# A six-block transformer decoder: block E projects its queries and scores them with the context's keys, in place of products of Wq and keys worked out ahead; all values times Wo ahead

## The chip, the cores and the metric

The kernel runs on the 8 cores of one Trainium2 chip. Each core works on 2 of the 16 sequences of the batch, 64 tokens each, so on 128 tokens of width 256. The cores do not exchange anything. The metric is the device time of the slowest core in microseconds. The median of 3 runs before the change is 148.21 us (148.13 to 148.26).

## What is computed

The reference is a decoder of two layers with three residual blocks each. The kernel calls the blocks A to F.

```
x = x + attention(layernorm(x))                 # A, 16 heads of 16
x = x + cross_attention(layernorm(x), ctx)      # B, 32 heads of 8, rotary
x = x + mixture(layernorm(x))                   # C
x = x + attention(layernorm(x))                 # D, 16 heads of 128, products with Wo
x = x + cross_attention(layernorm(x), ctx)      # E, 16 query heads, 8 key/value heads of 128
x = x + experts(layernorm(x))                   # F, 16 experts and a shared part
```

Block E is what changes:

```
q = (text_hidden @ Wq).reshape(B, T_text, 16, 128)       # text_hidden: 256 wide
k = (vision_tokens @ Wk).reshape(B, T_vis, 8, 128)       # vision_tokens: 128 wide
v = (vision_tokens @ Wv).reshape(B, T_vis, 8, 128)
k, v = repeat(k, 2), repeat(v, 2)                        # two query heads per key head
attn = softmax(mask(q @ k.T / sqrt(128)))
out = (attn @ v) @ Wo                                    # Wo: 2048 x 256
```

The context does not depend on x, so keys and values, and every product of them with weights alone, can be worked out before x reaches block E.

## The kernel before

All weights are float32. Each is loaded from memory once, on the queue of SyncE, in the order of use, into three large regions of SBUF ("low", "mid", "own") that are used over again: a load waits until the last reader of what it overwrites is done. TensorE (PE) accumulates in 8 banks of PSUM, 512 columns each. ScalarE (ACT) and VectorE (DVE) copy results out of the banks and do the softmax; GpSimd (POOL) works out the low parts of weights that are split into two float32r parts. All engines run lists written out by hand, and semaphores tie them together. PE executes its list in that order, so an operation that has to wait keeps everything behind it waiting.

Block D runs over 4 groups of 4 heads. For each group PE projects queries (bank 2), keys (bank 3) and values (bank 6 or 7), each as 8 products of 128x128 (`project_d`); scores them (`scores_d`, 8 products of 64 columns); sums the probabilities over the columns (`column_sums_d`, bank 5), since this block uses the probabilities transposed; and multiplies the scaled values with Wo (`output_d`, 12 products of float32r). DVE copies the keys, scales the values of the group before by the column sums, splits them, and then works the softmax of its own group (lines 1512 to 1534). `scores_d` of a group waits for the queries and keys to be copied; `column_sums_d` waits for the probabilities (`d_pd`).

Block E before: the scores of head h are normed x times (Wq_h k_h^T). The bracket, called a unit here, depends on the context alone. A unit (`unit_e`) is 4 products of 128x128 for one group of 4 heads and one half of x's width; there are 8, spread over blocks C (0 to 3) and D (4 to 7). Likewise values times Wo (`values_by_wo_e`), one piece for each of 8 key heads, 4 products of 64x256: pieces 0 to 5 are in and behind D, pieces 6 and 7 between the softmax steps of E. Behind the layer norm of E PE adds the mask (4 products into the banks of the scores), then scores all four groups (`scores_e`, 4 products with 256 columns each), and then alternates between transposes of the probabilities (`probs_e`) and products with the values times Wo (`output_e`). ACT copies each unit and each piece out of its bank, and takes the exponentials.

The F block is prepared in the meantime: ACT rounds its hidden weights into `f_parts` (`round_hidden`), POOL works out the rest (`hidden_rest`). `f_parts` lies over the region "low", so its three buffers come free with the weights there (`f_parts_free`).

Of the kernel before, what the change touches and what calls it, by code (L numbers as in the profile page):

```python
# [25 lines left out]
P = 128  # L26
B, S, D = 16, 64, 256
CORES = 8
NB = B // CORES
# [47 lines left out]
_place("mid", (GROUPS_D - 1) * GROUP * 1024, [("e_k", KV_E * P), ("e_g0", GROUP * D), ("e_g1", GROUP * D), ("e_v", KV_E * P)])  # L77
E_LATE = [("e_g2", GROUP * D), ("e_g3", GROUP * D)] + [(f"e{g}", GROUP * D) for g in range(GROUPS_E)]
_e_end = _place("low", _low_end - sum(words for _, words in E_LATE), E_LATE)
# [5 lines left out]
SECOND = dict(zip(("c_g0", "c_u0", "c_g1", "c_u1"), (f"f{b}" for b in range(1, 5)))) | dict(zip(("a_q", "a_k", "a_vo", "b_kv"), (f"f{b}" for b in range(5, BLOCKS_F)))) | {"b_q": "e_g2", "b_o": "e_g3"}  # L85
# [61 lines left out]
UNITS_E = [(g, c) for g in range(GROUPS_E) for c in range(KC)]  # L147
UNIT_E_BANKS = (5, 5, 6, 4, 0, 0, 0, 0)
WO_E_BANKS = (0, 0, 2, 3, 6, 5, 6, 6)
# [3 lines left out]
def decoder(nc, A, out):  # L153
    ctx = ExitStack()
    with ctx:
# [22 lines left out]
        e_g_late = sb("e_g_late", [P, 2, KC, GROUP, T])  # L178
# [7 lines left out]
        e_k, e_g_early, e_vT = sb("e_k", [P, KV_E, T]), sb("e_g_early", [P, 2, KC, GROUP, T]), sb("e_vT", [P, KV_E, T])  # L186
        areas = ExitStack()

        def ar(name, shape, dt=F32):
# [31 lines left out]
        e_vo = ar("e_vo", [P, KV_E, NB, D])  # L221
# [47 lines left out]
        (e_keys, e_keys_out, e_vals, e_vals_out, e_unit, e_unit_out, e_wo, e_wo_out, e_score, e_sub, e_exp, e_pd, e_tr, e_pT_out, e_o) = (  # L269
            sem("e_" + n) for n in ("keys", "keys_out", "vals", "vals_out", "unit", "unit_out", "wo", "wo_out", "score", "sub", "exp",  # L270
# [70 lines left out]
        def e_g(g):  # L341

            return (e_g_early if g < 2 else e_g_late)[:, g % 2]
# [7 lines left out]
        def f_parts_free(engine, b):  # L351

            if b == 0:
                engine.wait_ge(y_full, 3)
            elif b < BUFS_F:
                engine.wait_ge(e_unit, len(UNITS_E))
                if b == 2:
                    engine.wait_ge(e_wo, 4)
# [21 lines left out]
        def _(sp):  # L380
# [8 lines left out]
            for name in ("e_k", "b_q", "e_v", "b_o", "c_router", "c_shared", "c_g0", "c_u0", "c_g1", "e_g0", "c_u1", "c_down", "e_g1"):  # L389
                load(name)  # L390
# [24 lines left out]
        def _(pe):  # L415
# [60 lines left out]
            def values_by_wo_e(kv):  # L476
# [4 lines left out]
                for b in range(NB):  # L481
# [3 lines left out]
                last.then_inc(e_wo, 1)  # L485

            def unit_e(n, heads=range(GROUP)):

                g, c = UNITS_E[n]
                pe.wait_ge(*landing(f"e_g{g}"))  # L490
                pe.wait_ge(e_keys_out, g // 2 + 1)
                for h in heads:
                    at = (c * GROUP + h) * P
                    last = mm(ps[:, UNIT_E_BANKS[n], h * T:(h + 1) * T], w(f"e_g{g}", at, at + P), e_k[:, 2 * g + h // 2, :], True, True)
                if heads[-1] == GROUP - 1:
                    last.then_inc(e_unit, 1)
# [120 lines left out]
            unit_e(0)  # L617
# [32 lines left out]
            pe.wait_ge(e_unit_out, 1)  # L650
# [14 lines left out]
            unit_e(1, range(GROUP // 2))  # L665
            pe.wait_ge(c_basis, 1)
            pe.transpose(ps[:, 2, 0:T], basis[:], ident[:]).then_inc(c_basisT, 1)
            unit_e(1, range(GROUP // 2, GROUP))
# [4 lines left out]
            for n in (2, 3):  # L673
                unit_e(n)
            normed_transposes(3)

            def project_d(g, bank, part, done):
                for h in range(GROUP):
# [3 lines left out]
                last.then_inc(done, 1)  # L682
# [21 lines left out]
            def scores_d(g):  # L704
# [4 lines left out]
                else:  # L709
                    pe.wait_ge(e_unit_out, 4)  # L710
# [5 lines left out]
            def values_d(g):  # L716
                if g == 0:
                    pe.wait_ge(e_unit_out, 3)
                if g >= 2:
                    pe.wait_ge(d_v_out, g - 1)  # L720
                project_d(g, 6 + g % 2, 2, d_v)

            for g in range(GROUPS_D):
# [7 lines left out]
                if g == 1:  # L731
                    pe.wait_ge(e_unit_out, 5)
                    unit_e(5)
                elif g == 2:
                    pe.wait_ge(e_unit_out, 7)
                    unit_e(7)
                elif g == 3:
                    pe.wait_ge(e_wo_out, 1)
                    values_by_wo_e(1)
                if g:  # L740
                    column_sums_d(g - 1)
                if g < GROUPS_D - 1:
                    values_d(g)
                    scores_d(g)
                    if g == 0:
                        unit_e(4)
                    elif g == 1:
                        pe.wait_ge(e_unit_out, 6)
                        unit_e(6)
                        output_d(0)  # L750
                    else:
                        pe.wait_ge(e_unit_out, 8)
                        values_by_wo_e(0)
                else:
                    output_d(g - 2)
                    scores_d(g)
                    values_d(g)
# [989 lines left out]
```

## Time and profile before

| | us |
|---|---|
| median of 3 runs | 148.21 |
| the profiled execution, its own time | 149.64 |
| its span, slowest core (core 6) | 147.3 |
| spans of all cores | 144.3 to 147.3 |
| PE busy | 134.4 |
| VectorE busy | 91.9 |
| ScalarE busy | 80.1 |
| GpSimd busy | 61.8 |
| start of block D's projections | 53.74 |
| last product of block E | 108.20 to 110.15 |

The span runs from the first to the last instruction of a core. PE's busy time comes from pipelined matmuls whose shown durations overlap; the price of a matmul is therefore read from the distance of two starts. One float32 matmul leaves two records in the trace, a float32r one leaves one. The granted clock of TensorE was 1.0 of full speed throughout on this core. The 16 DMA engines moved 29.59 MB and were done at 103 us.

### The profile page before, as it was taken

Reading aid. Unit: us, or ns where it says so; the run is one execution under the profiler, and the core shown is the slowest. Engines: PE = TensorE matmul, PEld = TensorE weight load, DVE = VectorE, ACT = ScalarE, POOL = GpSimd, SP = SyncE. Lnnn points to the kernel's source line nnn. Section 1 sums busy time; section 2 is a strip of 40 time slices with the busy share of each in tenths; the row PEclk is TensorE's granted clock in tenths of the full one; section 3 lists DMA queues with packets and bytes.
Section 4 is the critical chain, followed back from the end, with each engine's and each line's share of the span. In section 5 each row is a group of like instructions: output and inputs, shape, how many; then the busy total and the mean of one; then the engine's idle time right before and its main releaser. Section 6 shows DMA issues by size and latency. Waiting matters only on the chain.

```text
span 147.3 us, 3015 instructions; the slowest of 8 cores (144.3 to 147.3 us)
## 1 busy us (share of the span) xinstructions
PE 134.4 (91%) x1095; PEld 111.9 (76%) x1095; DVE 91.9 (62%) x254; ACT 80.1 (54%) x160; POOL 61.8 (42%) x89
## 2 busy tenths in 40 slices
PE   6697999698989989999999998999998997999992
PEld 2294878486868979999998894855555987899992
DVE  0636865975658551547457387428925789999651
ACT  4055649586782165673333625144883998585550
POOL 4601056856981013498070430086461054237530
PEclk9999999999999999999999999999999999999999
DMA  4989999999999989979998932995000000000001
GB/s 118 216 230 332 337 332 283 288 300 316 352 332 316 338 267 348 308 258 369 327 333 269 367 146 78 300 279 253 4 0 0 0 0 0 4 2 0 0 0 36
DMA packets 6061, 29.59 MB, mean 201 GB/s; under 512 B 928, under 2 KB 1440, under 8 KB 4640
## 3 DMA queue, kind: packets, MB, share of 16 engines
q1 hardware_dynamic: 6048, 29.42, 62.3%
q8 instruction: 8, 0.13, 0.4%
q14 instruction: 5, 0.04, 0.1%
HBM read 29.29 MB, written 0.13 MB: 200 GB/s over the span
## 4 chain that ended last, share of the span: by engine, by line
PE 65%; DVE 17%; ACT 10%; issue 4%; DMA 2%; POOL 0%; DVEq 0%; ACTq 0%; POOLq 0%
PE ps L417 59%; DVE f_parts L373 3%; DMA x_sb<-in_x 2%; DVE stats L1293 2%; PE ps L862 1%; PE ps L511 1%; DVE e L1328 1%; PE ps L458 1%; DVE smax L1320 1%; PE ps L788 1%; ACT e L957 1%; ACT L1168 1%; ACT L1051 1%; DVE normed L1299 1%; ACT f_silu L1168 1%
## 5 line engine op out<-in xcount | busy, mean ns | idle before, releaser
L1212 POOL TENSOR_TENSOR w_lo<-w_mid,w_hi 128x256 fp32r<-128x256 f32 x31 | 25.0, 805 | 35.6 <-ACT w_hi L902 27.5
L417 PE MATMUL ps<-nT,w_mid 128*128 128x128 f32 x192 | 22.8, 276 | 0.3 <-DVE nT L1315 0.3
L417 PEld LDWEIGHTS ps<-nT,w_mid 128*128 128x128 f32 x192 | 22.0, 192 | 0.9 <-issue 0.8
L417 PE MATMUL ps<-f_parts,f_n_hi 128*128 128x352 f32 x72 | 16.8, 335 | 0.4 <-DVE f_n_hi L1567 0.2
L373 DVE TENSOR_TENSOR f_parts<-w_mid,f_parts 128x352 fp32r<-128x352 f32 (+1 forms) x18 | 13.4, 742 | 0.2
L902 ACT ACTIVATE f_parts<-w_mid 128x704 fp32r<-128x704 f32 x16 | 12.6, 794 | 0.0
L417 PEld LDWEIGHTS ps<-f_parts,f_n_hi 128*128 128x128 f32 x72 | 11.9, 188 | 0.8 <-DVE f_parts L373 0.4
L1195 POOL TENSOR_TENSOR rstd<-var,minus_half 128x1 f32<-128x1 f32 x6 | 3.3, 555 | 19.5 <-DVE var L1295 19.3
L1212 POOL TENSOR_TENSOR w_lo<-w_low,w_hi 128x256 fp32r<-128x256 f32 x12 | 8.7, 728 | 3.9 <-ACT w_hi L902 3.1
L902 ACT ACTIVATE w_hi<-w_mid 128x512 fp32r<-128x512 f32 (+2 forms) x12 | 9.1, 758 | 0.0
L902 ACT ACTIVATE e_vo<-ps 128x512 f32<-128x512 f32 x8 | 4.8, 596 | 7.6 <-PE ps L417 7.6
L417 PE MATMUL ps<-f_parts,f_n_lo 128*128 128x352 f32 x36 | 8.9, 326 | 0.0
L417 PE MATMUL ps<-w_low,e_vT 128*64 128x256 f32 x64 | 8.6, 390 | 0.0
L373 POOL TENSOR_TENSOR f_parts<-w_mid,f_parts 128x352 fp32r<-128x352 f32 (+1 forms) x6 | 7.1, 1184 | 3.2 <-ACT f_parts L902 3.0
L1517 DVE COPY dk<-ps 128x512 f32<-128x512 f32 x4 | 2.8, 691 | 8.4 <-PE ps L417 8.4
L1293 DVE BATCH_NORM_STATS2 stats<-ps 128x6 f32<-128x256 f32 x5 | 2.2, 432 | 7.2 <-PE ps L417 7.2
L417 PEld LDWEIGHTS ps<-f_parts,f_n_lo 128*128 128x128 f32 x36 | 6.3, 188 | 0.2 <-DVE f_n_lo L1573 0.2
L1168 ACT ACTIVATE f_silu<-ps,rstd 128x352 f32<-128x352 f32 x9 | 5.0, 556 | 2.4 <-PE ps L417 2.4
L1587 DVE SCALAR_TENSOR_TENSOR f_g<-f_silu,comb,ps 128x176 f32<-128x176 f32 x16 | 5.6, 394 | 0.2
L417 PE MATMUL ps<-busy 128*128 128x512 bf16 x12 | 4.6, 548 | 1.3 <-DVE busy L1362 1.3
L902 ACT ACTIVATE d_v_sb<-ps 128x512 f32<-128x512 f32 x4 | 2.4, 597 | 6.0 <-PE ps L417 6.0
L902 ACT ACTIVATE nT<-ps 128x128 f32<-128x128 f32 x7 | 1.9, 277 | 6.9 <-PE ps L417 6.3
(266 smaller groups left out, 333.8 us busy)
## 6 DMA issues: line engine op xcount, KB each, us to landing
w_mid<-in_w_d SPq DMA_DIRECT2D x4, 2048.0 KB, 26.1
w_mid<-in_w_f SPq DMA_DIRECT2D x7, 1088.0 KB, 11.1
w_low<-in_w_e SPq DMA_DIRECT2D x4, 512.0 KB, 12.8
w_low<-in_w_c_g SPq DMA_DIRECT2D x2, 512.0 KB, 13.4
w_low<-in_w_c_u SPq DMA_DIRECT2D x2, 512.0 KB, 14.7
w_mid<-in_w_e_g SPq DMA_DIRECT2D x2, 512.0 KB, 16.2
w_low<-in_w_e_g SPq DMA_DIRECT2D x2, 512.0 KB, 5.7
w_own<-in_w_f SPq DMA_DIRECT2D x1, 960.0 KB, 33.8
```

The lines of the kernel that those rows point to most:

```text
L373: engine.tensor_tensor(f_lo(b, lo, hi), w(f"f{b}", lo, hi), f_hi(b, lo, hi), ALU.subtract).then_inc(done, 1)
L417: return pe.matmul(o, lhsT, rhs, start=start, stop=stop, skip_group_check=True)
L458: pe.transpose(ps[:, 7 * k, 0:P], chunk, ident[:]).then_inc(ln_tr, 1)
L511: last = pe.transpose(ps[:, PROBS_T_BANKS[h.name][part], i * P:(i + 1) * P], e[:, n, i * P:(i + 1) * P], ident[:])
L788: last = pe.transpose(ps[:, PROBS_T_E[g], j * P:(j + 1) * P], e_p[:, g, 2 * j:2 * j + 2].rearrange("p h k -> p (h k)"), ident[:])
L902: return act.activation(dst, src, ACT.Copy)
L1168: act.activation(f_silu[:, b % 2, :], ps[:, 2 + b % 2, 0:WIDE_F], ACT.Silu, scale=rstd[:]).then_inc(f_silued, 1)
L1195: pool.tensor_tensor(rstd[:], var[:], minus_half[:], ALU.pow).then_inc(rstd_done, 1)
L1212: pool.tensor_tensor(split_lo(n)[:, c], split_src(n)[:, c], split_hi(n)[:, c], ALU.subtract).then_inc(w_lo_done, 1)
L1293: small(ve.bn_stats(stats[:], src))
L1517: ve.tensor_copy(dk[:].rearrange("p h b k -> p (h b k)"), ps[:, 3, :]).then_inc(d_k_out, 1)
L1587: last = ve.scalar_tensor_tensor(out=f_g[:, at:at + HID_F], in0=f_silu[:, b % 2, units], scalar=comb[:, expert:expert + 1], in1=bank[:, un ...
```

## The change

- Wq is loaded as it is (`e_q0` to `e_q3`, the same bytes as the four slabs `e_g0` to `e_g3`), and later: the first two slabs of Wo (`e0`, `e1`) take the early places in the load order, `e2` and `e3` follow when block C is done, then the last slab of D, then the four of Wq.
- Pieces 0 to 3 of values times Wo are worked out where units 0 to 3 were, in block C and behind it. Pieces 4 to 7 are worked out at the end of D. In D's groups no unit and no piece is left. The values of a group are projected in two halves around its scores, and the output product of group 0 moves from group 1 to group 2.
- Block E projects its queries (`queries_e`, 8 products of 128x128 a group, copied out by ACT into one of two buffers) and scores them against the keys (`scores_e`, 8 products of 64 stationary and 64 moving columns), in turns with one group's distance. DVE works groups 0 and 1 one after the other; of groups 2 and 3 it first does both maxima, then both sums.
- The region of late E weights moves to the third buffer of `f_parts`, so the first two buffers come free when block C is done; the third waits for all eight pieces and the first queries.

```
-for name in ("e_k", "b_q", ..., "c_g1", "e_g0", "c_u1", "c_down", "e_g1"):
+for name in ("e_k", "b_q", ..., "c_g1", "e0", "c_u1", "c_down", "e1"):
...
 sp.wait_ge(y_full, 3)
-for name in ("e_g2", "e_g3", "e0", "e1"):
+for name in ("e2", "e3"):
     load(name)
-sp.wait_ge(e_unit, 2 * KC)
+sp.wait_ge(e_keys, 2)
 sp.wait_ge(e_vals, 2)
-for name in (f"d{GROUPS_D - 1}", "e2", "e3"):
-    load(name)
+sp.wait_ge(e_wo, KV_E // 2)
+load(f"d{GROUPS_D - 1}")
+for g in range(GROUPS_E):
+    load(f"e_q{g}")
...
+def queries_e(g):                                  # PE
+    pe.wait_ge(*landing(f"e_q{g}"))
+    if g == 2:
+        pe.wait_ge(e_wo_out, KV_E)
+    elif g == 3:
+        pe.wait_ge(e_quer_out, 2)
+    for h in range(GROUP):
+        last = model_width(ps[:, Q_E_BANKS[g], h * T:(h + 1) * T], lambda k: (
+            w(f"e_q{g}", (h * KC + k) * P, (h * KC + k + 1) * P), nT[:, k, :]), 4 if g == h == 0 else None)
+    last.then_inc(e_quer, 1)
...
 for g in range(GROUPS_D):                          # PE, block D
     project_d(g, 2, 0, d_q)
     project_d(g, 3, 1, d_k)
-    if g == 1: unit_e(5)
-    elif g == 2: unit_e(7)
-    elif g == 3: values_by_wo_e(1)
     if g:
         column_sums_d(g - 1)
     if g < GROUPS_D - 1:
-        values_d(g)
+        values_d(g, range(GROUP // 2))
         scores_d(g)
-        if g == 0: unit_e(4)
-        elif g == 1: unit_e(6); output_d(0)
-        else: values_by_wo_e(0)
+        values_d(g, range(GROUP // 2, GROUP))
+        if g == 2:
+            output_d(0)
     else:
         output_d(1)
         scores_d(g)
         values_d(g)
+values_by_wo_e(4)
 pe.wait_ge(d_q_out, GROUPS_D)
-values_by_wo_e(2)
+values_by_wo_e(5)
 column_sums_d(GROUPS_D - 1)
-values_by_wo_e(3)
+values_by_wo_e(6)
 output_d(GROUPS_D - 2)
 output_d(GROUPS_D - 1)
-values_by_wo_e(4)
+values_by_wo_e(7)
 normed_transposes(4)
-values_by_wo_e(5)
...
 def scores_e(g):                                   # PE
-    pe.wait_ge(e_unit_out, 2 * (g + 1))
-    for k in range(KC):
+    pe.wait_ge(e_quer_out, g + 1)
+    for h in range(GROUP):
         for b in range(NB):
-            last = mm(ps[seq(b), SCORES_E[g], 0:GROUP * S], nT[:, k, seq(b)], e_g(g)[:, k, :, seq(b)], False, k == KC - 1)
+            last = mm(ps[seq(b), SCORES_E[g], h * S:(h + 1) * S], e_q[:, g % 2, h, seq(b)], e_k[:, 2 * g + h // 2, seq(b)],
+                      False, h == GROUP - 1)
...
-for g in range(GROUPS_E):
-    scores_e(g)
+queries_e(0)
+queries_e(1)
+scores_e(0)
+queries_e(2)
+scores_e(1)
+queries_e(3)
+scores_e(2)
 probs_e(0)
-values_by_wo_e(6)
+scores_e(3)
 output_e(0)
 probs_e(1)
-values_by_wo_e(7)
 probs_e(2)
 output_e(1)
 probs_e(3)
...
 for g in range(GROUPS_D):                          # ACT, block D
     copy(dq, ps[:, 2, :])
     round_weights(SPLIT_D + g)
-    if g < GROUPS_D - 1: values_d(g); exp_d(g)      # and the copies of units and pieces
-    else: round_hidden(1, 0); exp_d(g); values_d(g)
+    if g == GROUPS_D - 1:
+        round_hidden(1, 0)
+    exp_d(g)
+    values_d(g)
...
+queries_e(0)                                       # ACT, block E
 round_weights(SPLIT_F)
+queries_e(1)
+round_hidden(2, 0)
 exp_e(0)
-round_hidden(2, 0)
+queries_e(2)
+round_hidden(2, 1)
 exp_e(1)
+queries_e(3)
 probs_e(0)
 exp_e(2)
-values_by_wo_e(6)
-round_hidden(2, 1)
+exp_e(3)
 probs_e(1)
-exp_e(3)
-values_by_wo_e(7)
 probs_e(2)
```

## Rows read from the trace of the kernel before

**Rows 1.** Page, part 1: busy time, share of the span, instructions, by engine.

```profile
PE 134.4 (91%) x1095; PEld 111.9 (76%) x1095; DVE 91.9 (62%) x254; ACT 80.1 (54%) x160; POOL 61.8 (42%) x89
```

**Rows 2.** Chain of waits: start us, us, what; two pieces in D.

```profile
53.74 30.84 PE ps L417 x296
...
90.13 4.84 PE ps L417 x36
```

**Rows 3.** PE timeline in D: start us, us, line, op, records, idle.

```profile
59.27 0.69 PE L417 MATMUL ps<-dk,dq 128*64 128x64 f32 x16
59.88 1.16 PE L417 MATMUL ps<-e_k,w_low 128*128 128x128 f32 x8
60.88 3.74 PE L417 MATMUL ps<-nT,w_mid 128*128 128x128 f32 x32
64.45 1.06 PE L417 MATMUL ps<-e_k,w_low 128*128 128x128 f32 x8
65.26 0.37 PE L417 MATMUL ps<-d_p_hi,seq_ones_r 128*128 128x256 f32 x1
...
65.82 1.95 PE L417 MATMUL ps<-nT,w_mid 128*128 128x128 f32 x16
67.69 0.69 PE L417 MATMUL ps<-dk,dq 128*64 128x64 f32 x16
...
90.13 0.39 PE L417 MATMUL ps<-d_p_hi,seq_ones_r 128*128 128x256 f32 x1 [0.51 <-DVE d_p_lo L1287]
...
90.80 1.08 PE L417 MATMUL ps<-w_low,e_vT 128*64 128x256 f32 x8
91.82 0.39 PE L417 MATMUL ps<-w_hi,d_v_hi 128*128 128x256 f32 x1
```

**Rows 4.** Timeline of DVE, block D, groups 0 and 1.

```profile
64.65 0.69 DVE L1517 COPY dk<-ps 128x512 f32<-128x512 f32 x1 [1.30 <-PE ps L417]
66.02 0.69 DVE L1522 TENSOR_TENSOR ps<-d_v_sb,ps 128x512 f32<-128x512 f32 x1 [0.68 <-PE ps L417]
...
67.47 0.75 DVE L1510 TENSOR_TENSOR d_v_lo<-ps,d_v_hi 128x256 fp32r<-128x256 f32 x2
68.43 0.42 DVE L1528 TENSOR_REDUCE d_max<-ps 128x4 f32<-128x256 f32 x1 [0.20 <-PE ps L417]
...
71.35 0.42 DVE L1287 TENSOR_TENSOR d_p_lo<-ps,d_p_hi 128x256 fp32r<-128x256 f32 x1
```

**Rows 5.** Transfers into w_mid issued from 53.45 to 61 us.

```profile
L383 SPq DMA_DIRECT2D w_mid<-in_w_d x1: 506/506/506, 53.5 to 53.5; - x1
L383 SPq DMA_DIRECT2D w_mid<-in_w_f x1: 327/327/327, 60.7 to 60.7; - x1
...
DMA to landing us min/median/max: 14.3/15.4/16.4
```

**Rows 6.** Timeline of PE in block E.

```profile
96.66 1.08 PE L417 MATMUL ps<-w_low,e_vT 128*64 128x256 f32 x8
97.67 1.15 PE L417 MATMUL ps<-mask_r,same_seq_r 128*128 128x256 f32 x4
98.76 1.95 PE L417 MATMUL ps<-e_g_early,nT 128*64 128x256 f32 x16
...
106.82 1.08 PE L417 MATMUL ps<-e_vo,e_pT 128*64 128x256 f32 x8
...
108.20 1.95 PE L417 MATMUL ps<-e_vo,e_pT 128*64 128x256 f32 x16
```

**Rows 7.** Timeline of DVE in block E: one whole round.

```profile
102.61 0.41 DVE L1543 TENSOR_REDUCE e_max<-ps 128x4 f32<-128x256 f32 x1
...
104.46 0.41 DVE L1543 TENSOR_REDUCE e_max<-ps 128x4 f32<-128x256 f32 x1
```

**Rows 8.** Timeline of ACT: a copy of one bank; an exponential of E.

```profile
63.04 0.60 ACT L902 ACTIVATE dq<-ps 128x512 f32<-128x512 f32 x1
...
103.53 0.45 ACT L1118 ACTIVATE ps<-ps,rstd 128x256 f32<-128x256 f32 x1
```

More of the change, by code:

```diff
@@ L76 @@
 _mid_end = _place("mid", 0, [(f"d{g}", GROUP * 1024) for g in range(GROUPS_D)])
-_place("mid", (GROUPS_D - 1) * GROUP * 1024, [("e_k", KV_E * P), ("e_g0", GROUP * D), ("e_g1", GROUP * D), ("e_v", KV_E * P)])
-E_LATE = [("e_g2", GROUP * D), ("e_g3", GROUP * D)] + [(f"e{g}", GROUP * D) for g in range(GROUPS_E)]
-_e_end = _place("low", _low_end - sum(words for _, words in E_LATE), E_LATE)
+_place("mid", (GROUPS_D - 1) * GROUP * 1024, [("e_k", KV_E * P), ("e0", GROUP * D), ("e1", GROUP * D), ("e_v", KV_E * P)])
+E_LATE = [("e2", GROUP * D), ("e3", GROUP * D)] + [(f"e_q{g}", GROUP * D) for g in range(GROUPS_E)]
+_e_end = _place("low", 2 * 2 * HIDDEN_F, E_LATE)
 _f_end = _place("own", 0, [("a_q", 512), ("ctx", T), ("f_gate", KC * E_MOE), ("f0", HIDDEN_F + CHUNKS_OF[0] * D)])
@@ L146 @@
 KEYS_E_BANKS, VALUES_E_BANK = (4, 1), 6
-UNITS_E = [(g, c) for g in range(GROUPS_E) for c in range(KC)]
-UNIT_E_BANKS = (5, 5, 6, 4, 0, 0, 0, 0)
-WO_E_BANKS = (0, 0, 2, 3, 6, 5, 6, 6)
+WO_E_BANKS = (5, 5, 6, 4, 0, 2, 3, 6)
+Q_E_BANKS = (0, 7, 6, 7)
 NO_KEY = -2.0 ** 94
@@ L268, in decoder @@
         mask_done = sem("mask_done")
-        (e_keys, e_keys_out, e_vals, e_vals_out, e_unit, e_unit_out, e_wo, e_wo_out, e_score, e_sub, e_exp, e_pd, e_tr, e_pT_out, e_o) = (
-            sem("e_" + n) for n in ("keys", "keys_out", "vals", "vals_out", "unit", "unit_out", "wo", "wo_out", "score", "sub", "exp",
+        (e_keys, e_keys_out, e_vals, e_vals_out, e_quer, e_quer_out, e_wo, e_wo_out, e_score, e_sub, e_exp, e_pd, e_tr, e_pT_out, e_o) = (
+            sem("e_" + n) for n in ("keys", "keys_out", "vals", "vals_out", "quer", "quer_out", "wo", "wo_out", "score", "sub", "exp",
                                     "pd", "tr", "pT_out", "o"))
@@ L474, in values_e, with values_by_wo_e @@
                 last.then_inc(e_vals, 1)
-            def values_by_wo_e(kv):
+            def values_by_wo_e(kv, seqs=range(NB)):
                 g, j = divmod(kv, 2)
@@ L480, in values_by_wo_e @@
                 pe.wait_ge(e_vals_out, kv // GROUP + 1)
-                for b in range(NB):
+                for b in seqs:
                     for h in range(2):
@@ L484, in values_by_wo_e @@
                         last = mm(ps[seq(h), WO_E_BANKS[kv], b * D:(b + 1) * D], e_vT[:, kv, seq(b)], w(f"e{g}", at, at + D), True, True)
[L485 to L496, printed above, removed]
+                if seqs[-1] == NB - 1:
+                    last.then_inc(e_wo, 1)
+            def queries_e(g):
[8 more added lines that the diff above has]
+                last.then_inc(e_quer, 1)
             def narrow_scores(h, c):
@@ L614, in _ @@
             narrow_output(HB, "b_o", 0, 1)
-            unit_e(0)
+            values_by_wo_e(0)
             normed_transposes(2)
@@ L664, in _, with project_d @@
             pe.wait_ge(c_silued, 2)
-            unit_e(1, range(GROUP // 2))
+            values_by_wo_e(1, range(1))
             pe.wait_ge(c_basis, 1)
             pe.transpose(ps[:, 2, 0:T], basis[:], ident[:]).then_inc(c_basisT, 1)
-            unit_e(1, range(GROUP // 2, GROUP))
+            values_by_wo_e(1, range(1, NB))
             pe.wait_ge(c_basisT_out, 1)
             mm(y, basisT[:], w("c_down", 2 * D, 3 * D), False, True).then_inc(y_full, 1)
-            for n in (2, 3):
-                unit_e(n)
+            for kv in (2, 3):
+                values_by_wo_e(kv)
             normed_transposes(3)
-            def project_d(g, bank, part, done):
-                for h in range(GROUP):
+            def project_d(g, bank, part, done, heads=range(GROUP)):
+                for h in heads:
                     last = model_width(ps[:, bank, h * T:(h + 1) * T], lambda k: (
@@ L681, in project_d @@
                         3 if g == part == h == 0 else None)
-                last.then_inc(done, 1)
+                if heads[-1] == GROUP - 1:
+                    last.then_inc(done, 1)
             def column_sums_d(g):
@@ L1553, in probs_e @@
                                         op1=ALU.mult).then_inc(e_pd, 1)
-            exponents_e(0)
-            exponents_e(1)
-            probs_e(0)
-            exponents_e(2)
-            probs_e(1)
-            exponents_e(3)
-            probs_e(2)
-            probs_e(3)
+            for g in range(2):
+                exponents_e(g)
+                probs_e(g)
+            for g in range(2, GROUPS_E):
+                exponents_e(g)
+            for g in range(2, GROUPS_E):
+                probs_e(g)
             layernorm(5)
@@ L1676, in _shared_layouts @@
     for n in range(GROUPS_E):
-        g[f"w_e_g{n}"] = cat(*[q[c * P:(c + 1) * P, h * P:(h + 1) * P].T for c in range(KC) for h in range(n * GROUP, (n + 1) * GROUP)])
+        g[f"w_e_q{n}"] = cat(*[q[k * P:(k + 1) * P, h * P:(h + 1) * P] for h in range(n * GROUP, (n + 1) * GROUP) for k in range(KC)])
         g[f"w_e{n}"] = cat(*[o[h * P:(h + 1) * P] for h in range(n * GROUP, (n + 1) * GROUP)])
```

116 lines of the change are left out of this document (41 added, 75 removed).

## The prediction, before the result was known

> **What bounds the kernel now.** I read the page's busy shares first, then the chain of waits, then TensorE's timeline through blocks D and E, and VectorE's beside it. The page puts PE at 91% of a 147.3 us span, with the other three engines far below [rows 1]. The reader should not stop there: the chain says where this is a bound. Through block D it is one unbroken PE piece of 30.84 us with 296 matmul records, from 53.74 to 84.6, and after one softmax chain a second PE piece of 4.84 us to 94.97 [rows 2]. So in D a matmul taken away is time taken away, as long as the chain of VectorE behind it stays shorter than what PE has left to do. In E the span from 95.0 to the last output product at 110.15 (108.20 plus 1.95) [rows 6] is shared: PE is nearly always busy there too, but with filler that the change takes away and replaces.
>
> **Prices.** All are differences of start times of neighbours on PE, since the shown durations overlap. A float32 product of two 128x128 tiles makes two records. Eight of them (a projection of 4 heads) take 1.87 us (65.82 to 67.69), sixteen 3.57 us (60.88 to 64.45). One product unit of Wq with keys (4 products) takes 0.81 us (64.45 to 65.26), and 1.00 us when it follows scores (59.88 to 60.88); of that some 0.1 us belongs to the change of tile width, not to the unit. The 8 small score products (64 stationary columns, 64 moving) take 0.61 us. One values-times-Wo piece takes 1.02 us (90.80 to 91.82), the column sums 0.56 us [rows 3].
>
> **Block C.** Four units become four Wo pieces. Three of them run while PE would wait for a layer norm anyway: their place is behind the last product into y. Only the second stands on the path, in two halves between the last products of C. It costs 1.02 in place of 0.81 to 1.00 us: I take +0.1, the ends are 0 and +0.2. The transfers are renamed, not resized: e0 and e1 stand where the two early Wq slabs stood.
>
> **Block D.** Out go units 4 to 7: four times 0.81 is 3.24 us. Out go four Wo pieces (the pieces 0 to 3 of before): 4 times 1.02 is 4.08. Out goes the idle 0.51 before the last column sums, because two Wo pieces now cover it instead of one [rows 3]. In come pieces 4, 5 and 6: 3.06. (Before, piece 4 ran behind the last product of D in the layer norm's shadow; now piece 7 does, so neither counts.) The output product of group 0 only moves from group 1 to group 2. Sum: 3.24 + 4.08 + 0.51 - 3.06 = 4.77, so D shortens by 4.8 us.
>
> This stands only if the softmax chain still fits. It begins when the keys of a group are projected: 0.2 us later VectorE copies them (0.69), then scales, rounds and splits the values of the group before (66.02 to 68.22, 2.20), then runs maximum to low part of the probabilities (68.43 to 71.77, 3.34) [rows 4]. Back to back this is 0.2 + 0.7 + 2.2 + 3.34 = 6.45 us from the end of the key projection to the next column sums. What PE has in that time after the change, in group 1: column sums 0.56, half the values 0.94, scores 0.61, the other half 1.04, then queries and keys of group 2, 3.57: 6.72. In group 2 it also has an output product of 1.5. In group 3: 0.56, output product 1.53, scores 0.61, values 1.97, two Wo pieces 2.04: 6.71. So PE arrives 0.25 us after VectorE is done, twice. Before, two more units (1.8 us) stood in each group's cover; now the column sums stand close to a wait. Splitting the values in two halves is what gives scores their early place; ScalarE then exponentiates before it copies the values, which the next scaling needs 2 us later. I cost both at nothing; if ScalarE were late by more than the 0.25, the excess counts in full at both places.
>
> **Transfers.** Ahead of the fourth D slab stand two slabs of 512 KB instead of four, behind it four instead of two. Before, it was issued at 53.5 and landed at latest at 69.9; PE will ask for it at about 75.0 (53.74, plus 6.3 for group 0, 6.7 for group 1 and 8.25 for group 2). The first F slab has the same bytes ahead of it: issued at 60.7, landed by 77.1 at latest (75.0 at the earliest) [rows 5]. ScalarE wants it in group 3 at about 78.4. Both are in time. Later F slabs are released by the value projections and GpSimd's splits, which come earlier, so they land earlier.
>
> **Block E.** PE's order after the change is: transposes, four mask products, queries 0 and 1, scores 0, queries 2, scores 1, queries 3, scores 2, transposes of probabilities 0, scores 3, output 0, transposes 1 and 2, output 1, and so on. On the time axis of before, where y is complete at 94.97:
> masks start at 96.66, where before a Wo piece stood, and take 1.09 to 97.75 [rows 6]. Queries 0 and 1 take 3.57, to 101.3; scores 0 0.61, to 101.9; queries 2 1.97 with the change of width, to 103.9; scores 1 to 104.5; queries 3 to 106.5; scores 2 to 107.1; the transposes 0.37, scores 3 to 108.2. From here the end hangs on VectorE: after the lag of 0.1 it takes 0.9 for the maximum and subtraction of group 3 and 1.0 for the sum and scaling of group 2 (one whole round is 1.85, 102.61 to 104.46) [rows 7], to 110.15. In this time PE has only output 0 and one pair of transposes (1.38) and idles 0.6. Then two times transposes and output, 1.38 each (106.82 to 108.20), and the last output 0.98 [rows 6]: 113.9. Before: 110.15. E is longer by 3.8 us. The lower bound is PE without any wait or change of width, 3.0; the upper one is 5.0, if each of the four small score groups costs PE about what a Wq unit does (0.9 in place of 0.61) on top.
>
> ScalarE's four new query copies are 0.60 each [rows 8]; each is wanted 2 to 3 us after its projection, except the last, wanted 1.0 us after it. I cost them at nothing.
>
> Of this form the row says 0.61 us for 8 products, 16 records [rows 3], and the sum goes by it. The Trainium skill, "TensorE: Matmul & The Clock Gate", section "LDWEIGHTS (loading the stationary operand)", says that a weight load takes its number of columns divided by 1.2, in ns, whatever streams behind it, which speaks against many small products. For 16 loads of 64 columns that is an estimate of 0.85 us a group. By that rule E would be 1.0 us longer than by the row, and the kernel about what it was; by the row the loads cost less than that.
>
> **Block F.** Its instructions are the same, its weights are there earlier, and ScalarE's last table load keeps its place against the end of E. I cost it at nothing.
>
> **Sum.** +0.1 - 4.8 + 3.8 = -0.9 us. The profiled execution took 149.64 us, 2.3 us around its span of 147.3; the median is 148.21, 1.4 below it. A difference of 0.9 us carries over unchanged: 147.3 us.
>
> **Rivals.**
> 1. E costs only its bare matmuls (+3.0) and D saves up to 5.2 (the idle and the gaps at changes of width go too): about -1.9, 146.3. For it: PE idles little in E even now. Against: scores 3 comes last and the VectorE tail after it is fixed.
> 2. The cover in D is gone: the column sums wait for VectorE in groups 1 and 3. If the chain grows by 0.7 us (one more copy in line, say the key copy after the scaling), PE waits 0.45 twice: -0.9 + 0.9 = 0, 148.2. For it: the one wait of before, 0.51 us, stood at this very place [rows 3]. Against: the chain's pieces above are of the same trace.
> 3. Slower: ScalarE holds the query copies. Copies 2 and 3 stand in its program order behind the exponentials of groups 0 and 1 (0.45 each) [rows 8] and two roundings of F's weights. Scores 3 has 0.3 us of slack before it waits for copy 3. From 1.2 us of lateness on the gain is gone; if copy 3 comes only after the exponential of a late group 1, one VectorE round (1.85) behind, E grows by 1.85 - 0.3 = 1.55, and the time is 148.21 - 0.9 + 1.55 = 148.9. For it: nothing in E has so many engines in a ring. Against: the ring scores, exponential, copy, scores takes 0.6 + 0.9 + 0.45 + 0.6, some 2.6 us, and two groups of PE's work, 5.1 us, cover it.
> 4. The small score products cost as much as the larger ones because each pays for loading its weights, however little streams behind: 0.9 a group, +1.2, 148.5. The row of the same form in D is against it. The Trainium skill's rule above is this rival's ground.
>
> **How the numbers follow.** The forecast (-0.9, its own range -1.5 to -0.3) has 0.53; rival 1 0.15, rival 2 0.12, rival 3 0.16, rival 4 0.04. A measurement of this kernel can tell about 0.2% (0.3 us) from no change. Faster: 0.51 + 0.15 and 0.01 of rival 2, 0.67. The same: 0.02 of the forecast, 0.09 of rival 2, 0.02 of rival 4, 0.13. Slower: the remainder, 0.20. The range for 8 in 10 goes from the edge of rival 1, 146.3, to 148.6, which takes in rivals 2 and 4 and the mild half of rival 3; the forecast's own is 146.7 to 147.9.
>
> **What would show it.** D: y complete for the fourth time 4.8 us earlier, with no wait over 0.1 us before column sums. E: y to y 19.0 us instead of 15.2, PE idle once for 0.6 us before the transposes of group 2, released by the probabilities of VectorE, and no wait of PE for a query copy. The small scores at 0.6 us a group. The fourth D slab and the first F slab land before they are asked for. The forecast is wrong if D saves under 4 us (the cover was too thin) or E grows by over 4.5 (a wait in the ring, or the small products).

## The result and the profile after

The changed kernel takes 146.47 us (median of 5 runs, 146.35 to 147.31), the kernel before 148.26 in the same comparison. The ratio is 0.9868 with a 95% interval of 0.9838 to 0.9898: 2.0 us faster, 1.5 to 2.4. One of the five runs of before, at 160.84 us, was a slow one, and the ratio leaves it out. The forecast was 147.3, 0.9 us faster: right in direction and within its range, but less than half of the size.

The page of the changed kernel, slowest core; its profiled execution took 147.31 us around a span of 145.6:

```profile
span 145.6 us, 3080 instructions; the slowest of 8 cores (142.4 to 145.6 us)
...
PE 133.1 (91%) x1127; PEld 111.5 (77%) x1127; DVE 91.9 (63%) x254; ACT 78.3 (54%) x156; POOL 61.7 (42%) x89
```

PE's busy time fell by only 1.3 us against [rows 1], and its clock is at full speed (1.0 on every core; before, too, except on core 2, which had 0.91 in its first 20 us). The kernel is better followed by blocks. The first instruction of each layer norm on VectorE marks a boundary, and from block B to E the distance of two such marks is the same within 0.03 us on every core but one; in F, which holds the output's store, it spreads by up to 0.2 us. Medians of the 8 cores:

| us | block A | B | C | D | E | F to the end |
|---|---|---|---|---|---|---|
| before | 14.2 to 16.6 | 15.25 | 15.05 | 44.24 | 15.21 | 37.11 |
| after | 14.2 to 16.6 | 15.26 | 15.46 | 38.90 | 18.41 | 37.07 |
| forecast of the change | 0 | 0 | +0.1 | -4.8 | +3.8 | 0 |
| measured change | none | +0.01 | +0.41 | -5.34 | +3.20 | -0.04 |

The sum is -1.8 us, the whole measured gain. The one core that stands out is core 1 of before, whose D took 45.29 us, 1.05 more than the others. PE waited there for a transfer, the Wq slab that unit 4 needs:

```profile
57.82 1.16 PE L417 MATMUL ps<-e_k,w_low 128*128 128x128 f32 x8 [0.96 <-DMA w_low<-in_w_e_g]
```

On no core of the changed kernel does PE wait for a transfer in D: the slabs that now come in that place are first read at the end of D. The medians do not hold this, and no run shows whether it moves the total.

Block A differs by 2.4 us between cores of one and the same execution, before and after; comparisons of spans of single cores are therefore worth little here, and the blocks are what the experiments below are read by.

The chain of waits of the changed kernel, in D and E:

```profile
54.22 35.87 PE ps L418 x344
...
91.85 9.90 PE ps L418 x116
...
102.78 0.44 DVE e_max L1525
...
104.24 0.50 DVE e_p L1534
```

Block D is now one PE piece without a break, 35.87 us, where before a softmax chain of VectorE stood between two pieces [rows 2]. In E PE holds the chain to the last scores; then VectorE holds it for two us (102.78 to 104.74), and PE again.

PE's timeline in D, groups 1 and 3 (start us, us, line, operation, records, idle before):

```profile
59.47 4.73 PE L418 MATMUL ps<-nT,w_mid 128*128 128x128 f32 x40
63.96 0.36 PE L418 MATMUL ps<-d_p_hi,seq_ones_r 128*128 128x256 f32 x1
...
65.51 0.69 PE L418 MATMUL ps<-dk,dq 128*64 128x64 f32 x16
...
70.61 0.36 PE L418 MATMUL ps<-d_p_hi,seq_ones_r 128*128 128x256 f32 x1
...
83.38 1.95 PE L418 MATMUL ps<-w_low,e_vT 128*64 128x256 f32 x16
85.25 0.38 PE L418 MATMUL ps<-d_p_hi,seq_ones_r 128*128 128x256 f32 x1
```

No record in D behind the first has an idle time before it. The sequence is that of the forecast, and the column sums come 0.3 us after VectorE's probabilities were done in group 1 and 0.2 us in group 3. VectorE's rows for that:

```profile
64.24 0.69 DVE L1499 COPY dk<-ps 128x512 f32<-128x512 f32 x1 [1.31 <-PE ps L418]
...
66.97 0.41 DVE L1510 TENSOR_REDUCE d_max<-ps 128x4 f32<-128x256 f32 x1
...
69.88 0.42 DVE L1269 TENSOR_TENSOR d_p_lo<-ps,d_p_hi 128x256 fp32r<-128x256 f32 x1
...
84.61 0.42 DVE L1269 TENSOR_TENSOR d_p_lo<-ps,d_p_hi 128x256 fp32r<-128x256 f32 x1
```

The key copy starts 0.28 us after the column sums' place at 63.96, the low part of the probabilities is done at 70.30 (69.88 plus 0.42), and PE arrives at 70.61; in group 3 it is 85.03 against 85.25. From key projection to probabilities it took 6.34 us where the forecast had 6.45 from [rows 4].

PE's timeline in E:

```profile
91.61 0.71 PE L418 MATMUL ps<-mask_r,same_seq_r 128*128 128x256 f32 x4
92.16 3.78 PE L418 MATMUL ps<-nT,w_low 128*128 128x128 f32 x32
95.87 0.69 PE L418 MATMUL ps<-e_k,e_q 128*64 128x64 f32 x16
96.49 2.05 PE L418 MATMUL ps<-nT,w_low 128*128 128x128 f32 x16
...
102.05 0.69 PE L418 MATMUL ps<-e_k,e_q 128*64 128x64 f32 x16
...
104.78 0.44 PE L778 MATMUL ps<-ident,e_p 128*128 128x128 f32 x2 [0.74 <-DVE e_p L1534]
```

The four mask products, priced at 1.09 us from [rows 6], take 0.55 (91.61 to 92.16). A small score group takes 0.62 us (95.87 to 96.49), as in D [rows 3]. The last query copy is done in time, at 101.77 against the scores' start at 102.05. The one wait is the forecast one, for VectorE's probabilities of group 2, 0.74 us.

The transfers: the fourth D slab, issued at 53.2, landed after 11.7 us, at 64.9, in place of 69.9 at latest [rows 5]; PE asked for it at 75.2. The first F slab landed by 75.1 at the latest, ScalarE took it at 78.6.

### The profile page after: what moved, and what is told of

Same layout as the page of the kernel before. It is cut to its first block, busy times and chain, and to the rows that moved or that the text cites. A ratio compares the mean times of both kernels' runs of the same rounds, so it can differ in the third digit from the quotient of the medians.

```text
span 145.6 us, 3080 instructions; the slowest of 8 cores (142.4 to 145.6 us)
## 1 busy us (share of the span) xinstructions
PE 133.1 (91%) x1127; PEld 111.5 (77%) x1127; DVE 91.9 (63%) x254; ACT 78.3 (54%) x156; POOL 61.7 (42%) x89
## 4 chain that ended last, share of the span: by engine, by line
PE 69%; DVE 13%; ACT 9%; issue 4%; DMA 2%; POOL 0%; DVEq 0%; ACTq 0%; POOLq 0%
PE ps L418 64%; DVE f_parts L372 3%; DMA x_sb<-in_x 2%; DVE stats L1275 2%; PE ps L854 2%; PE ps L514 1%; DVE e L1310 1%; DVE smax L1302 1%; PE ps L459 1%; ACT e L950 1%; ACT L1150 1%; ACT L1044 1%; DVE normed L1281 1%; PE ps L778 1%; ACT f_silu L1150 1%
## 5 line engine op out<-in xcount | busy, mean ns | idle before, releaser
L894 ACT ACTIVATE f_parts<-w_mid 128x704 fp32r<-128x704 f32 x16 | 12.6, 793 | 0.0
L418 PE MATMUL ps<-nT,w_low 128*128 128x128 f32 x88 | 11.9, 293 | 0.1
L418 PEld LDWEIGHTS ps<-nT,w_low 128*128 128x128 f32 x88 | 11.1, 204 | 0.5 <-issue 0.4
L1063 ACT ACTIVATE ps<-ps 128x256 f32<-128x256 f32 x4 | 1.5, 368 | 13.5 <-DVE ps L1511 13.5
L1598 DVE TENSOR_TENSOR f_g_lo<-ps,f_g_hi 128x256 fp32r<-128x256 f32 (+1 forms) x9 | 3.6, 395 | 3.2 <-ACT f_g_hi L894 2.9
```

The costliest lines, as they stand in the source:

```text
L418: return pe.matmul(o, lhsT, rhs, start=start, stop=stop, skip_group_check=True)
L894: return act.activation(dst, src, ACT.Copy)
L1063: act.activation(scores, scores, ACT.Exp, scale=float(P) ** -0.5).then_inc(d_exp, 1)
L1598: ve.tensor_tensor(f_g_lo[:, b % 2, 0:n - T], ps[:, 6 + b % 2, T:n], f_g_hi[:, b % 2, 0:n - T], ALU.subtract).then_inc(f_glo, 1)
```

## Experiments

Each was compared with the kernel before on the same chip. Where totals scatter by more than what is looked for, the block times above decide; for C, D and E they repeat to 0.03 us.

### Did the price of the masks hold a wait?

The chain of waits of the kernel before, at the start of E, has a piece that the forecast did not use:

```profile
97.79 0.61 ACT e_vo L902
...
98.44 1.42 PE ps L417 x9
```

ScalarE's copy of Wo piece 5 (97.79 to 98.40) lies inside the stretch from 97.67 to 98.76 that was read as four mask products. The fourth mask product goes into bank 5, which that piece occupied. The first kernel frees it of that:

```
-WO_E_BANKS = (0, 0, 2, 3, 6, 5, 6, 6)
+WO_E_BANKS = (0, 0, 2, 3, 6, 6, 6, 6)
 normed_transposes(4)
+pe.wait_ge(e_wo_out, 5)
 values_by_wo_e(5)
-    pe.wait_ge(e_wo_out, (0, 3, 4, 6)[g])
+    pe.wait_ge(e_wo_out, (0, 3, 4, 4)[g])
...
-pe.wait_ge(e_wo_out, 5)
+pe.wait_ge(e_wo_out, 6)
 values_by_wo_e(6)
```

> The kernel before, with Wo piece 5 put into bank 6 in place of bank 5, so that the mask products of E wait for the copy of piece 4 only. Theory: the four mask products cost PE 0.55 us, and the 1.09 us read before held 0.54 us of waiting for ScalarE's copy of piece 5; the mask rows then start and end within 0.55 us, block E (from y to y) takes 14.7 in place of 15.2 us, and the kernel is 0.5 us faster than before. Rival: the products themselves are dearer when they follow products of 64 columns, and the price was right for that place; then the masks keep 1.1 us and the time is that of before.

PE in E of this kernel:

```profile
96.77 0.73 PE L417 MATMUL ps<-mask_r,same_seq_r 128*128 128x256 f32 x4
97.43 1.95 PE L417 MATMUL ps<-e_g_early,nT 128*64 128x256 f32 x16
```

The masks take 0.66 us in place of 1.09, and E 14.80 in place of 15.21. So 0.43 us of the price was the wait. The remaining 0.11 above the 0.55 of the changed kernel I put down to their place behind products of 64 columns; that is argued, not shown. The rival, that the whole price belongs to the products at this place, falls. The total, however, did not move: ratio 1.001 (0.998 to 1.004). In the profiled execution the last stage was longer on five cores, 38.2 us in the median of all, and there the store of the output took 3.0 to 3.7 us from issue to the end of the span, in place of 2.1.

The second kernel asks whether that was chance, by another way to the same end: the fourth mask product behind the first scores.

```
 for g in range(GROUPS_E):
+    if g == GROUPS_E - 1:
+        scores_e(0)
     if g:
         pe.wait_ge(e_wo_out, (0, 3, 4, 6)[g])
     mm(ps[:, SCORES_E[g], ...], same_seq_r[:], mask_r[:]..., True, False)
-for g in range(GROUPS_E):
+for g in range(1, GROUPS_E):
     scores_e(g)
```

> The kernel before, with the fourth mask product of E, the only one that needs the copy of Wo piece 5, behind the first scores. Theory: as with the piece in another bank E takes 14.8 us in place of 15.2. In that other run the total did not move (ratio 1.001), and in its profiled execution the output store took 3.0 to 3.7 us on five cores in place of 2.1. If that was chance, the total now falls by 0.4 us, ratio 0.997, with the store at 2.1 us; if an earlier end of E by itself lengthens the store, it shows again and the ratio is 1.000.

E took 15.15 us, only 0.06 less: the scores moved ahead by it, but the fourth mask now stood between two groups of scores and the last group came hardly earlier. The store again took 3.3 to 3.6 us on four cores, and the total was 1.005 of before (1.002 to 1.007). Each kernel has one profiled execution, and the longer store stands in both; as E was hardly shorter in the second, a shorter E isn't what brings it on. The rows of transfers of core 1 and of core 0 of the first of the two (the output's row: KB, us to landing):

```profile
out<-x_sb SPq DMA_DIRECT2D x1, 128.0 KB, 2.9
```

```profile
out<-x_sb SPq DMA_DIRECT2D x1, 128.0 KB, 1.7
```

It landed after 2.9 us on the one and after 1.7 on the other. What delays it is open.

### Is C's 0.43 us the form of the pieces?

PE in block C of the changed kernel, first where it waits for ScalarE, then at the end:

```profile
43.27 0.39 PE L418 MATMUL ps<-mix,pickT 128*128 128x8 f32 x2 [0.68 <-ACT pickT L894]
...
47.98 1.13 PE L418 MATMUL ps<-w_low,shT 128*128 128x256 f32 x4
49.04 0.65 PE L418 MATMUL ps<-w_mid,e_vT 128*64 128x256 f32 x4
49.63 0.33 PE L670 MATMUL ps<-ident,basis 128*128 128x128 f32 x1
49.89 0.65 PE L418 MATMUL ps<-w_mid,e_vT 128*64 128x256 f32 x4
50.47 0.70 PE L418 MATMUL ps<-w_low,basisT 128*128 128x256 f32 x2
```

The two halves of piece 1 take 0.59 and 0.58 us, and the transpose between them holds PE for 0.26. One experiment gives the same slots full tiles; piece 1 itself is left out, so its part of the values is missing in the result:

```
-values_by_wo_e(1, range(1))
+full_tiles(range(1))       # 2 products of 128x128 tiles, 128 columns, out of the same slab
...
-values_by_wo_e(1, range(1, NB))
+full_tiles(range(1, NB))
```

> The changed kernel, with Wo piece 1 (block C) replaced by four products of 128x128 tiles with 128 columns out of the same slab of weights, as a Wq unit was before; piece 1's values are left wrong. Theory: C's 0.43 us more is the form of the piece (64 stationary and 256 moving columns, between products of full width): with full tiles each half takes 0.45 us, the basis transpose and the half behind it follow without a gap, and C is back at 15.05 us, 0.4 us shorter than 15.46. Rival: it is the place of the loads or the copy of the piece out of the bank; then C stays at 15.46.

```profile
47.83 1.13 PE L418 MATMUL ps<-w_low,shT 128*128 128x256 f32 x4
48.80 0.61 PE L418 MATMUL ps<-e_k,w_mid 128*128 128x128 f32 x4
49.24 0.27 PE L678 MATMUL ps<-ident,basis 128*128 128x128 f32 x1
49.35 0.61 PE L418 MATMUL ps<-e_k,w_mid 128*128 128x128 f32 x4
49.90 0.70 PE L418 MATMUL ps<-w_low,basisT 128*128 128x256 f32 x2
```

C took 15.04 us, exactly that of before, with 0.44 and 0.55 us for the halves and 0.11 for the transpose. So the 0.42 us come from the form of the products, 64 stationary and 256 moving columns in place of 128 and 128. Of them 0.15 + 0.03 us is in the halves, 0.15 in the transpose behind the first, 0.10 in the start of the first (47.98 to 49.04 is 1.06, against 0.97 here). The last two, 0.25 us, lie outside the halves, at neighbours that are the same in both kernels. That they come from the change of width is argued; no run here separates the width from the rest of the form. The total was 0.9855 of before (0.982 to 0.989).

The other takes the first half away from the path, into a wait that PE has anyway:

```
 wide(6, "c_u0", c_up, 0, 256)
+values_by_wo_e(1, range(1), 7)             # bank 7
 pe.wait_ge(c_router_out, 2)
...
+pe.wait_ge(e_wo_out, 2)
 wide(7, "c_u1", c_up, 0, 256)
...
-values_by_wo_e(1, range(1))
```

ScalarE copies that half out of bank 7 behind the first Silu, and all counts of pieces behind it are one higher.

> The changed kernel, with the first half of Wo piece 1 moved from the end of block C into the 0.68 us in which PE waits for ScalarE's copy of the picked router weights (into bank 7, copied out by itself). Theory: block C is 0.43 us longer than before because half a Wo piece between products of 128 columns costs PE 0.59 us in place of 0.45, plus 0.15 at each return to 128 columns, and the basis transpose stands behind it; without it the transpose follows as soon as the basis is ready, and C is 0.4 us shorter (15.05 us), ratio to before 0.984. Rival: C is longer for another reason (transfers, ScalarE's copies); then it stays at 15.45 us. Rival 2: the half does not fit the gap and delays VectorE's chain by as much as it saves.

C took 15.10 us, 0.36 less, and the total 146.16 us (146.07 to 146.29), ratio 0.984 (0.981 to 0.988): the lowest ratio of all kernels here. Its interval overlaps that of the changed kernel, so the 0.36 us rest on the block times and not on the totals. PE at the half piece and around the basis transpose:

```profile
41.71 0.65 PE L418 MATMUL ps<-w_mid,e_vT 128*64 128x256 f32 x4
42.48 0.39 PE L418 MATMUL ps<-mix,pickT 128*128 128x8 f32 x2
...
48.50 0.30 PE L671 MATMUL ps<-ident,basis 128*128 128x128 f32 x1 [0.18 <-DVE basis L1457]
48.73 0.65 PE L418 MATMUL ps<-w_mid,e_vT 128*64 128x256 f32 x4
```

The half now lies ahead of the product that waited 0.68 us for ScalarE (43.27 in the changed kernel), whose wait has vanished (42.48), and the transpose follows the basis at once.

### How thin is the cover in D?

The values whole ahead of the scores:

```
-values_d(g, range(GROUP // 2))
+values_d(g, range(GROUP))
 scores_d(g)
-values_d(g, range(GROUP // 2, GROUP))
```

> The changed kernel, with the values of D's groups 0 to 2 projected whole ahead of the scores, as before the change. Theory from VectorE's rows of the changed kernel: VectorE is still splitting the values of the group before when the scores end (it starts the maximum at once, 66.97), so scores that end 0.9 us later cost it 0.2 us at most, and the 0.31 us of slack before the column sums takes that: D keeps 38.9 us, ratio to before 0.987. Rival, the forecast's own: the cover is thin, what PE has left behind the scores shrinks by 0.9 us, and the column sums wait 0.6 us in groups 1 and 2: D 39.5 to 40.1 us.

D took 38.89 us, the same to 0.01, and the total was 0.988 (0.983 to 0.993). Splitting the values in halves brings nothing to the time. In the changed kernel the scores of group 1 end at 66.12, but VectorE is still at the values of the group before and starts the maximum at 66.97. With the values whole it starts 0.12 us behind the end of the scores (66.29 to 66.41), and the slack before the column sums is 0.13 us in place of 0.31. So the halves are worth 0.18 us of slack, which nothing here needs.

The chain made longer, by a second copy of the keys:

```
+small(ve.tensor_copy(dk[:]..., ps[:, 3, :]))
 ve.tensor_copy(dk[:]..., ps[:, 3, :]).then_inc(d_k_out, 1)
```

> The changed kernel, with VectorE's copy of the keys made twice in each group of D (0.72 us more in the chain, the same result). Theory: the slack before the column sums is 0.31 us in group 1 and 0.22 us in group 3, over 1.7 us in group 2, and 1.0 us in group 0, where the second copy also delays the scores by some 0.7 us: D grows by 0.7 + 0.4 + 0.5 = 1.6 us, to 40.5 us, ratio to before 0.998. Rival: VectorE has slack that the rows do not show, or the waits fall into each other's shade; then D grows by under 1 us.

D took 40.69 us, 1.79 more (expected 1.6), and the total was that of before again, 0.9995 (0.997 to 1.002). PE's waits:

```profile
58.84 0.69 PE L418 MATMUL ps<-dk,dq 128*64 128x64 f32 x16 [0.66 <-issue]
...
65.74 0.69 PE L418 MATMUL ps<-dk,dq 128*64 128x64 f32 x16 [0.20 <-issue]
66.36 4.73 PE L418 MATMUL ps<-nT,w_mid 128*128 128x128 f32 x40
71.06 0.38 PE L418 MATMUL ps<-d_p_hi,seq_ones_r 128*128 128x256 f32 x1
...
86.30 0.39 PE L418 MATMUL ps<-d_p_hi,seq_ones_r 128*128 128x256 f32 x1 [0.49 <-DVE d_p_lo L1269]
```

The scores of group 0 wait 0.66 us and those of group 1 0.20, now for the key copy (a semaphore that the trace puts down to no engine), and the last column sums 0.49. By the distance of starts, against the changed kernel, the scores of group 0 lose 0.73 us, those of group 1 0.25, the column sums of group 1 0.21 (4.70 in place of 4.49 from 66.36 to 71.06) and the last ones 0.57: together 1.76 of the 1.79. The slack in the changed kernel is what its rows say, a few tenths: 0.7 us more in VectorE's chain takes back the whole gain of the change.

### What is a unit worth?

The kernel before without the units 4 and 6, which stood behind scores (their halves of the scores are missing in the result):

```
 if g == 0:
-    unit_e(4)
 elif g == 1:
-    pe.wait_ge(e_unit_out, 6)
-    unit_e(6)
     output_d(0)
```

> The kernel before, without Wq units 4 and 6 in D, the two that stand behind scores (their halves of E's scores read the other half of the same group; those scores are wrong). Theory, by the distance of starts: PE saves 1.00 and 0.91 us, D goes from 44.24 to 42.35 us. Rival, the forecast's price: only 0.81 us each goes, since the change of width behind the scores is then paid by what follows; D 42.6 us. In total 1.6 to 1.9 us under before, ratio 0.988.

D took 42.46 us, 1.78 less: 0.89 us a unit. That lies between the two prices expected: of the 0.1 to 0.2 us by which a unit behind scores starts its successor later, half goes with the unit and half is paid by the next. The total was 0.9935 (0.991 to 0.996), 1.0 us less; here, too, a part of the gain in D did not arrive. On two cores the store took 0.1 to 0.2 us more, which is too little to account for the 0.8 us; why they are missing is open.

### Can E be made shorter?

Three changes of order on PE were tried; all failed.

The last scores ahead of the first transposes:

```
 scores_e(2)
-probs_e(0)
 scores_e(3)
+probs_e(0)
```

> The changed kernel, with the last scores of E ahead of the transposes of the first probabilities on PE. Theory: the end of E hangs on the last scores and VectorE's tail behind them, PE idles 0.74 us in it; the last scores start when ScalarE's last query copy is done, 0.25 us earlier, and E becomes 0.25 us shorter (18.15 us), the ratio to before 0.985. Rival: the end of E hangs on PE's own work, and what is moved ahead pushes the rest back: no change, 0.987. Rival 2: the last scores now wait for the query copy longer than that, and E grows.

```profile
101.23 0.69 PE L418 MATMUL ps<-e_k,e_q 128*64 128x64 f32 x16 [0.16 <-ACT e_q L894]
101.85 0.44 PE L778 MATMUL ps<-ident,e_p 128*128 128x128 f32 x2
102.76 1.08 PE L418 MATMUL ps<-e_vo_early,e_pT 128*64 128x256 f32 x8 [0.47 <-ACT e_pT L894]
103.78 0.95 PE L778 MATMUL ps<-ident,e_p 128*128 128x128 f32 x4
```

E took 18.63 us, 0.22 more (ratio 0.987, 0.984 to 0.991). The scores did come earlier, with a wait of 0.16 for the query copy, but output 0 then waited 0.47 us for the copy of the transposed probabilities, and the transposes of groups 1 and 2 (103.78, four records) stood behind it. Whether that wait is what costs the 0.22 us is asked next.

With the transposes of group 1 put into that wait:

```
 scores_e(3)
 probs_e(0)
-output_e(0)
 probs_e(1)
+output_e(0)
 probs_e(2)
```

> The changed kernel, with PE's order at the end of E: scores 3, transposes 0, transposes 1, output 0, transposes 2, output 1. Moving scores 3 ahead alone made E 0.22 us longer: PE then waited 0.47 us for ScalarE's copy of the first transposed probabilities and stood 0.2 us late at the transposes of group 2. Theory: with transposes 1 put into that wait PE is free when VectorE's probabilities of group 2 come, 0.25 us earlier than in the changed kernel, and E takes 18.15 to 18.2 us in place of 18.41. Rival: the copies on ScalarE, behind two exponentials there, are what is late; then output 1 waits for them and E stays at 18.4 or above.

```profile
103.99 0.44 PE L778 MATMUL ps<-ident,e_p 128*128 128x128 f32 x2 [0.45 <-DVE e_p L1534]
```

```profile
102.02 0.38 ACT L894 ACTIVATE e_pT<-ps 128x256 f32<-128x256 f32 x1 [1.24 <-PE ps L778]
102.30 0.81 ACT L1098 ACTIVATE ps<-ps,rstd 128x256 f32<-128x256 f32 x2
```

In the changed kernel the first of the two exponentials stood here:

```profile
102.72 0.45 ACT L1098 ACTIVATE ps<-ps,rstd 128x256 f32<-128x256 f32 x1 [0.19 <-DVE ps L1526]
```

E took 18.61 (ratio 0.988, 0.985 to 0.991). The rival was right, in another place: ScalarE's exponentials of groups 2 and 3 stand in its list behind the copy of the first transposed probabilities. That copy came later with the transposes, so both exponentials did, and VectorE's probabilities of group 2 with them (0.45 us of wait at 103.99). Counted from the start of E's layer norm, the exponential of group 2 starts after 13.2 us here (102.30 less 89.14) and after 12.6 in the changed kernel (102.72 less 90.11). In the kernel with only the scores moved it is 13.2 as well (102.61 less 89.44), and E ends within 0.02 us of this one although output 0 waits 0.47 us there and 0.25 here. So in both kernels the late exponentials hold the end of E, and not PE's wait for the copy.

The combination with the half piece in C:

> The changed kernel with that tail of E and with the first half of Wo piece 1 in the wait for the picked router weights (which took 0.36 us off block C). Theory: the two are in different blocks and add up: C 15.1, E 18.2, together 0.6 us under the changed kernel, ratio to before 0.983. Rival: the tail gains nothing, then C alone, 0.985.

C 15.11 and E 18.61: the two do add up, but E's part is a loss. Ratio 0.989 (0.986 to 0.992), worse than the half piece alone.

The mask products ahead of Wo piece 7, in the shadow of the layer norm:

```
+pe.wait_ge(mask_done, 1)
+for g in range(GROUPS_E): ...              # the four mask products
 pe.wait_ge(d_v_out, GROUPS_D - 1)
 values_by_wo_e(7)
 pe.wait_ge(e_wo_out, 5)
 normed_transposes(4)
```

> The changed kernel, with the four mask products ahead of Wo piece 7, between block D's last product and E's transposes. Theory: PE idles 0.27 us there while VectorE works the layer norm; masks are 0.55 us, so the transposes come 0.28 us later and the queries 0.27 us earlier, and E is 0.27 us shorter (18.15 us), ratio to before 0.985. Rival: the late transposes make the copies of normed x late as well and the queries wait for them: no gain.

```profile
90.74 0.44 PE L459 MATMUL ps<-ident,normed 128*128 128x128 f32 x2
91.54 3.81 PE L418 MATMUL ps<-nT,w_low 128*128 128x128 f32 x32 [0.36 <-DVE nT L1297]
```

E took 18.57 us, 0.16 more (ratio 0.987, 0.984 to 0.991). The rival was right: in the changed kernel the masks stand exactly where PE would wait for the copies of the transposed x. Without them there PE waits 0.36 us, and the transposes themselves come 0.12 us later behind the start of the layer norm.

## Why the prediction came out as it did

The mechanism held: D lost what was taken out of it, no wait came in its place, and E's end hangs on the VectorE tail behind the last scores. What failed is the size of terms. The mask products in E were priced at 1.09 us where they take 0.55; D's terms were 0.5 us too small in sum; and the Wo piece in C cost four times the +0.1 that it was given. The last error has the other sign and hides 0.3 us of the first two, which is luck.

**Block D, -4.8 forecast, -5.34 measured.** The step "Out go units 4 to 7: four times 0.81" was too low: the experiment gives 0.89 for the two that stand behind scores, in all 0.16 us more. "In come pieces 4, 5 and 6: 3.06" was too high: two pieces in a row take 1.87 us, not 2.04. The idle of before was 0.58 between starts, not 0.51. Together 0.4 of the 0.57 us. The rest, net, I put down to queries and keys, 3.49 us now, but 3.76 in group 3 of before between a Wo piece ahead and one behind; that this is the change of width is argued from the rows, not shown by an experiment. The mechanism held: no wait in D.

**The cover in D.** The forecast's slack of 0.25 us was right to some hundredths (0.31 and 0.22), and the longer chain confirmed it. What the halves of the values are for was overrated: "Splitting the values in two halves is what gives scores their early place" is true, but VectorE isn't free then, and the halves are worth 0.18 us of slack and no time.

**Block E, +3.8 forecast, +3.2 measured.** One step failed: "masks start at 96.66" and "take 1.09". It took the distance of two starts as a price where a wait lay in between, one that the chain of waits names. The price is 0.55. The start was off as well: from the complete y to the masks 1.69 us were forecast (94.97 to 96.66) and 1.50 measured (90.11 to 91.61), as the masks now follow the transposes at once. Queries 0 and 1 took 3.71 us instead of 3.57. From the end of the masks to the end of the last scores 10.43 us was measured and 10.45 forecast, and the tail behind them, VectorE and then PE, was 5.8 and 5.7; PE's one idle in it was 0.74 us where 0.6 was forecast.

**Block C, +0.1 forecast, ends 0 and +0.2, measured +0.41.** The step that compared "1.02 in place of 0.81 to 1.00" failed: it took both prices from long stretches in D, and left out that the two halves stand each by itself between products of full width. That the form of the piece at this place is the cause is shown with full tiles, to 0.01 us; that it is the four changes of width is argued, from the 0.25 us at the unchanged neighbours.

**Transfers, ScalarE's copies, block F.** Costed at nothing, and in the medians nothing was measured. The rows of the slowest core did not show that on one core of before PE waited 0.96 us for a Wq slab in D, a wait that the change takes away.

**The rivals.** Rival 2 (cover gone) did not come: no wait; but its condition, 0.7 us more in the chain, was made, and it cost 1.8 us, twice the 0.9 that the forecast priced: 0.78 us at the two column sums that it named, and 0.98 at the scores of groups 0 and 1, which the key copy also holds up. Rival 3 (query copies): the slack was 0.3 us as reckoned, nothing waited. Rival 4 (weight loads of the small products) is ruled out by 0.61 to 0.62 us a group. The estimate by the Trainium skill ("TensorE: Matmul & The Clock Gate", section "LDWEIGHTS (loading the stationary operand)") of 0.85 us a group, with the 16 loads one behind the other, is too high for this form here; the measurement decides. Rival 1, -1.9 us, had the size nearly right. Of its two parts, D came out near what it said (5.2). E at +3.2 came near its bare matmuls, +3.0, by luck: PE did idle in E, 0.74 us, and what made E shorter than forecast was the mask price, which the rival did not name.

Of the gap of 0.9 us between forecast and result, D makes 0.5, E 0.6, C -0.3, by blocks.

## What to carry to other kernels

A price read as the distance of two starts holds whatever waited in between; before it goes into a sum, look in the chain of waits for another engine inside the stretch. On TensorE price small products at their new place: a half piece takes 0.47 us where two pieces follow each other (83.38 to 85.25 is 1.87 for four halves), but 0.59 between products of another form, where it also starts 0.10 later itself and holds up its successor by another 0.15. And when filler leaves an engine, write down the slack that remains behind it: here 0.2 to 0.3 us, and 0.7 us more in the other engine's chain took the whole gain back.

## What the runs showed that was not expected

The output's store, 128 KB at the very end, took 2.0 to 2.4 us from issue to the end of the span on all cores of eleven of the thirteen kernels, but 3.0 to 3.7 on five and 3.3 to 3.6 on four cores of the two variants of the kernel before with other masks. In those, 0.4 and 0.06 us saved in E did not reach the total (1.001 and 1.005), and the second kernel is slower than before by more than its E explains. Its cause stays open: the two kernels differ from the one before in E alone, and the store's own instruction is the same.
